# Row maxima turned in fp32 before they are split, in a fused two-layer attention kernel

## What was changed

For SELF, TensorE transposes the 128x8 fp32 maxima; VectorE then splits the 8x128 result in PSUM into three bf16 parts, and each part is loaded by its own DMA once made. GpSimd's residual of SELF's first half waits for the shift. The turn of the normalised rows (job "hT") and the projections behind it move to later slots in L0's first half, and the turn in CROSS's first half with the first two early projections.

```diff
-    for t, kind in ((0, "oT"), (2, "out"), (4, "hT"), (6, "k"), (8, "q")):
+    for t, kind in ((0, "oT"), (2, "out"), (5, "hT"), (7, "k"), (9, "q")):
         near(3, t).smalls.append(Job(kind, L0, 0))
-    near(3, 10).loads += [("queries", 4), ("queries", 5)]
+    near(3, 11).loads += [("queries", 4), ("queries", 5)]
...
-    near(11, 4).smalls.append(Job("hT", CROSS, 0))
+    near(11, 5).smalls.append(Job("hT", CROSS, 0))
...
-        near(11, 5 + i).smalls.append(early[i])
+        near(11, 7 + 2 * i).smalls.append(early[i])
...
-        max_parts = sb("max_parts", [P, NPART * MAX_ROWS], BF16)
-        max_rows = sb("max_rows", [NPART * MAX_ROWS, P], BF16)
+        max_rows = sb("max_rows", [MAX_ROWS, NPART, P], BF16)
...
 load_max_rows, SyncE, SELF:
-                    sp.wait_ge(*job.use.read)
-                    d = queries[PR:PR + NPART, unit.slot, part * PH:(part + 1) * PH, :]
-                    dst = bass.AP(tensor=d.tensor, offset=d.offset, ap=[list(d.ap[0]), [P, MAX_ROWS], [1, P]])
-                    sp.dma_start(dst, max_rows[0:NPART * MAX_ROWS, :]).then_inc(job.loaded_at[0], 16)
+                    for k, made in enumerate((job.first_at, job.second_at, job.use.read)):
+                        sp.wait_ge(*made)
+                        d = queries[PR + k:PR + k + 1, unit.slot, part * PH:(part + 1) * PH, :]
+                        dst = bass.AP(tensor=d.tensor, offset=d.offset, ap=[list(d.ap[0]), [P, MAX_ROWS], [1, P]])
+                        sp.dma_start(dst, max_rows[:, k, :]).then_inc(job.loaded_at[0], 16)
...
 GpSimd, job "out":
-                            if job.st is not SELF or job.half:
+                            if job.by_act:
+                                pool.wait_ge(shift_made, 1)
+                            else:
                                 pool.wait_ge(*job.hat_at)
...
 split_maxima, VectorE (its step 0, the reduction into neg_max, stays):
-                        nc.vector.tensor_copy(max_parts[:, 0:n], neg_max[:, :]).then_inc(max_first.sem, 1)
-                        nc.vector.tensor_tensor(neg_max[:, :], neg_max[:, :], max_parts[:, 0:n], ALU.subtract).then_inc(max_rest.sem, 1)
-                        nc.vector.tensor_copy(max_parts[:, n:2 * n], neg_max[:, :]).then_inc(max_second.sem, 1)
-                        nc.vector.tensor_tensor(max_parts[:, 2 * n:3 * n], neg_max[:, :], max_parts[:, n:2 * n], ALU.subtract).then_inc(max_ready.sem, 1)
...
 small, VectorE, job "max", SELF:
-                            nc.vector.tensor_copy(max_rows[:, :], b[0:NPART * MAX_ROWS, 0:P]).then_inc(use.read[0], 1)
+                            x = b[0:MAX_ROWS, 0:P]
+                            nc.vector.tensor_copy(max_rows[:, 0, :], x).then_inc(max_first.sem, 1)
+                            dve.wait_ge(*job.first_at)
+                            nc.vector.tensor_tensor(x, x, max_rows[:, 0, :], ALU.subtract).then_inc(max_rest.sem, 1)
+                            dve.wait_ge(*job.rest_at)
+                            nc.vector.tensor_copy(max_rows[:, 1, :], x).then_inc(max_second.sem, 1)
+                            dve.wait_ge(*job.second_at)
+                            nc.vector.tensor_tensor(max_rows[:, 2, :], x, max_rows[:, 1, :], ALU.subtract).then_inc(use.read[0], 1)
...
 work, TensorE, job "max", SELF:
-                            mm = nc.tensor.matmul(b[0:NPART * MAX_ROWS, 0:P], max_parts[:, :], ident_b[:, :], start=True, stop=True)
+                            mm = nc.tensor.transpose(b[0:MAX_ROWS, 0:P], neg_max[:, :], ident[:, :])
```

More of the change, by code:

```diff
@@ L529, in build @@
         max_ready = signal("max_parts_ready")
+        max_first, max_rest, max_second = signal("max_row_first_part"), signal("max_row_rest"), signal("max_row_second_part")
         rest_step = signal("projection_rest")
@@ L603, in build @@
                 if job.kind == "max":
-                    job.loaded_at = max_loaded[job.of.unit.slot * NPASS + job.of.part].next(1 if job.of.st is SELF else NPAR)
+                    job.loaded_at = max_loaded[job.of.unit.slot * NPASS + job.of.part].next(NPART if job.of.st is SELF else NPAR)
+                    if job.of.st is SELF:
+                        job.first_at, job.rest_at, job.second_at = max_first.next(), max_rest.next(), max_second.next()
                     max_at[job.of.n] = job
@@ L649, in build @@
         y_stored = sem("y_stored")
-        max_step, max_first = signal("max_negated"), signal("max_first_part")
-        max_rest, max_second = signal("max_rest"), signal("max_second_part")
+        max_step = signal("max_negated")
         recip_made = signal("reciprocals_made")
@@ L827, in load_max_rows @@
                     unit, part = job.of.unit, job.of.part
-                    sp.wait_ge(*job.use.read)
                     if unit.st is not SELF:
+                        sp.wait_ge(*job.use.read)
                         n = 2 * PB * HT
@@ L1212, in split_maxima @@
                         nc.vector.tensor_reduce(neg_max[:, :], part_max[:, one.n % 2, 0:n * one.st.NCH].rearrange("p (r c) -> p r c", c=one.st.NCH),
-                                                AX.X, ALU.max, negate=True).then_inc(max_step.sem, 1)
+                                                AX.X, ALU.max, negate=True).then_inc((max_ready if one.st is SELF else max_step).sem, 1)
                     if one.st is not SELF:
@@ L1224, in split_maxima @@
                         return
-                    if step == 1:
-                        dve.wait_ge(*max_step.next())
-                        nc.vector.tensor_copy(max_parts[:, 0:n], neg_max[:, :]).then_inc(max_first.sem, 1)
-                    if step == 2:
-                        dve.wait_ge(*max_first.next())
-                        nc.vector.tensor_tensor(neg_max[:, :], neg_max[:, :], max_parts[:, 0:n], ALU.subtract).then_inc(max_rest.sem, 1)
-                    if step == 3:
-                        dve.wait_ge(*max_rest.next())
-                        nc.vector.tensor_copy(max_parts[:, n:2 * n], neg_max[:, :]).then_inc(max_second.sem, 1)
-                    if step == 4:
-                        dve.wait_ge(*max_second.next())
-                        nc.vector.tensor_tensor(max_parts[:, 2 * n:3 * n], neg_max[:, :], max_parts[:, n:2 * n], ALU.subtract).then_inc(max_ready.sem, 1)
                 def add_mask(slot, c):
@@ L1352, in _ @@
                     adds = list(slot.masked) if slot.step else []
-                    steps = [(split, k) for k in range(5 if split.st is SELF else 3)] if split else []
+                    steps = [(split, k) for k in range(1 if split.st is SELF else 3)] if split else []
                     steps += [(norm, k) for k in (0, 1, 2, None, 3)] if norm else []
@@ L1381, in _ @@
                     if split and (split.st is SELF or not slot.step):
-                        for k in range(5 if split.st is SELF else 3):
+                        for k in range(1 if split.st is SELF else 3):
                             split_maxima(split, k)
```

## What the kernel has to compute

```python
def layer0(x, ctx):                  # 16 heads of 16, 512 queries, 1601 keys
    xn, kvn = rmsnorm(x, gq), rmsnorm(ctx, gkv)
    q, k, v = heads(xn @ wq.T), heads(kvn @ wk.T), heads(kvn @ wv.T)
    attn = softmax(einsum('bshd,bkhd->bhsk', q, k) * 16 ** -0.5)
    return xn + merge(attn @ v) @ wo.T + bo

def layer1(x, ctx, mask):
    h = layernorm(x, attn_ln_w, attn_ln_b)
    x = x + mha(h, h, q_w, q_b, k_w, v_w, v_b, o_w, o_b, mask=mask)   # self, 512 keys
    h = layernorm(x, cross_ln_w, cross_ln_b)
    x = x + mha(h, ctx, cq_w, cq_b, ck_w, cv_w, cv_b, co_w, co_b)     # cross, 1601 keys
    h = layernorm(x, mlp_ln_w, mlp_ln_b)
    return x + gelu(h @ fc1_w.T + fc1_b) @ fc2_w.T + fc2_b

return layer1(layer0(x, ctx), ctx, mask)     # all float32
```

## The kernel as it stood

| what | value |
|---|---|
| time, median of 2 runs | 556.78 us (555.37 to 558.19) |
| profiled execution | 558.95 us, span 557.2 us on the slowest core, 545.1 us on the fastest |
| busy: TensorE / VectorE / ScalarE / GpSimd | 89% / 71% / 66% / 19% |
| first cast of the maxima (L1227), 8 of them | 172 ns least, 1037 ns median, 1107 ns most |
| each of its three followers (L1230, L1233, L1236) | 166 to 170 ns median |
| copy of the turned parts (L1264), 8 of them | 273 ns median |
| the shift of the normalisation (L1315), 1 of it | 1218 ns |

### Its profile

One profiled execution on the slowest core, in us unless ns is written; L12 is line 12 of the kernel. 1 busy time (PEld: TensorE's weight loads), 2 busy tenths in 40 slices (PEclk: granted clock), 3 DMA queues, 4 the chain that ended last, 5 costly groups with the idle time before them and its releaser, 6 DMA issues. The chain is left out here.

```text
span 557.2 us, 11432 instructions; the slowest of 8 cores (545.1 to 557.2 us)
## 1 busy us (share of the span) xinstructions
PE 493.6 (89%) x4133; PEld 231.0 (41%) x4133; DVE 394.6 (71%) x966; ACT 366.0 (66%) x645; POOL 108.4 (19%) x126
## 2 busy tenths in 40 slices
PE   3688999999999988896888878799999999989898
PEld 3554334343333433463343543333343333334476
DVE  2547768999999843265999956887889999971130
ACT  2552067988989868641577667156789999976821
POOL 5300020100591010023455535110100000010010
PEclk9998589999999999998899979976999999998999
DMA  7067762304300003236122001074000000000000
GB/s 212 8 139 116 91 168 57 61 3 135 138 1 3 1 2 92 83 105 124 35 67 43 16 21 30 1 109 137 1 27 24 2 1 1 3 1 1 2 19 19
DMA packets 30162, 29.23 MB, mean 52 GB/s; under 512 B 5252, under 2 KB 26741, under 8 KB 30101
## 3 DMA queue, kind: packets, MB, share of 16 engines
q1 hardware_dynamic: 28861, 27.73, 21.1%
q10 hardware_dynamic: 1248, 0.79, 0.8%
HBM read 21.71 MB, written 6.42 MB: 51 GB/s over the span
## 5 line engine op out<-in xcount | busy, mean ns | idle before, releaser
L1419 ACT ACTIVATE probs<-psum,score_scale 128x512 f32<-128x512 f32 (+1 forms) x416 | 252.2, 695 | 42.3 <-PE psum L1625 41.0
L1197 DVE TENSOR_REDUCE part_max<-psum 128x1 f32<-128x401 f32 (+1 forms) x512 | 256.4, 564 | 30.6 <-PE psum L1675 30.0
L1707 PE MATMUL psum<-probs,values_ctx 128*17 128x256 f32 (+1 forms) x1664 | 133.5, 394 | 1.3 <-ACT probs L1419 1.3
L1675 PE MATMUL psum<-keys_l,queries 48*128 48x401 f16 (+1 forms) x256 | 76.3, 360 | 5.4 <-DVE part_max L1197 2.5
L1675 PE MATMUL psum<-keys_cross,queries 48*128 48x401 f16 (+1 forms) x265 | 74.7, 352 | 6.5 <-DVE part_max L1197 3.4
L1625 PE MATMUL psum<-queries,keys_cross 50*128 50x256 f16 (+1 forms) x416 | 52.9, 283 | 3.8 <-ACT probs L1419 2.9
L1625 PE MATMUL psum<-queries,keys_l 50*128 50x256 f16 (+1 forms) x416 | 50.9, 275 | 4.0 <-ACT probs L1419 2.6
L981 POOL TENSOR_TENSOR probs<-probs,masks 128x512 f32<-128x512 f32 x32 | 40.7, 1272 | 45.5 <-ACT probs L1425 45.5
L1007 POOL TENSOR_TENSOR t_rstd<-t_spread,neg_half 128x2 f32<-128x2 f32 x6 | 4.2, 707 | 231.0 <-DVE t_spread L1308 231.0
L1675 PEld LDWEIGHTS psum<-keys_cross,queries 48*128 48x128 f16 x265 | 22.3, 96 | 62.8 <-DVE part_max L1197 39.7
L1707 PEld LDWEIGHTS psum<-probs,values_ctx 128*17 128x17 f32 (+1 forms) x1664 | 28.1, 96 | 48.4 <-issue 41.9
(11 more groups left out here) (155 smaller groups left out, 555.8 us busy)
## 6 DMA issues: line engine op xcount, KB each, us to landing
keys_cross<-k_parts_cross SPq DMA_DIRECT2D x12, 200.1 KB, 4.8
masks<-in_L_xattn_fc_w SPq DMA_DIRECT2D x2, 1024.0 KB, 13.0
keys_cross<-in_ctx_T SPq DMA_DIRECT2D x2, 800.5 KB, 7.6
probs<-in_ctx SPq DMA_DIRECT2D x3, 512.0 KB, 9.3
queries<-q_parts_self SPq DMA_DIRECT2D x24, 64.0 KB, 2.4
k_parts_L<-mask_parts SPq DMA_DIRECT2D x6, 200.5 KB, 5.0
k_parts_cross<-keys_self SPq DMA_DIRECT2D x6, 200.5 KB, 3.3
keys_l<-k_parts_L SPq DMA_DIRECT2D x6, 200.1 KB, 7.2
```

The source lines that it names most:

```text
L1197: op = nc.vector.tensor_reduce(dst, bank(use)[:, 0:cw], AX.X, ALU.max)
L1419: nc.scalar.activation(weights_of(c), bank(use)[0:r], ACT.Exp, scale=score_scale[0:r, SC[one.st]:SC[one.st] + 1]).then_inc(use.read[0], 1)
L1675: mm = nc.tensor.matmul(bank(use)[:, 0:cw], queries_h[e * PW:e * PW + KP, unit.slot, b, qt * P:(qt + 1) * P], keys(st)[e * PW:e * PW + KP, ...
L1707: last = nc.tensor.matmul(o_ps[32 * j:32 * j + VH, part * HQ:(part + 1) * HQ], values(st)[0:r, unit.g, t, one.head(j), :], probs[0:r, of.n ...
```

## A guess before measuring

The prediction took VectorE to set the pace in the self-attention stage and summed 4.5 (split) + 1 (shift) + 1 (last stage's turns) + 0.5 (first stage's) = 7 us: 556.8 becomes 550 us, range 545.5 to 555.5.

## Measured

Change in run time: -1.6%.

The changed kernel took 549.09 us (median of 11 runs) against 558.09 us for the kernel before (median of 10). The ratio is 0.9844, 95% interval 0.9811 to 0.9877: 1.56% or 8.7 us faster (0.0156 x 558.09), with 6.9 to 10.5 us inside the interval. The profiled executions took 558.95 and 552.14 us.

A forecast was written before the change was run, and what follows sets the result against it.

The forecast's parts named there:

- VectorE sets the pace in the self-attention stage: Self-attention stage: VectorE is busy 9.73 of 10 us, against TensorE 8.70 and ScalarE 7.81, so its time is counted.
- TensorE's wait of 1.29 us for the parts: Self-attention stage: this wait goes too, but VectorE was busy during it, so nothing is added.
- The split: Eight self-attention passes: about 2.0 us each becomes about 1.2, freeing 5 to 6 us, counted as 4.5.
- The shift: Self-attention stage, once: 1.22 us beside GpSimd's residual should become 0.2 behind it, a gain of 1 us.
- The later turns in the last attention stage: Last stage: turns and first large projection starved ScalarE for 2.72 us; spaced out, they give perhaps 1 us.
- The later turns in the first stage: First stage: the same turns as in the last stage, moved later, give perhaps 0.5 us.
- The way to the other side: Self-attention: three late loads delay the next pass's scores, 2 us in each of eight, near 566 us; slower by over 2%: 0.03.

## Afterwards

### Why the prediction was right

The main cause of the gain of 1.56% (8.7 us, 6.9 to 10.5) is that VectorE, which sets the pace of the masked self-attention stage, is no longer held by GpSimd in the split of the maxima. There a cast of 128x8 numbers took 1.10 us while GpSimd added masks beside it, and 0.17 us without that. In the kernel before, five of the eight casts and one last subtraction were held so, on every core. With the old split kept as it was and GpSimd's addition made to wait until it was done, every cast took 0.17 us; the four middle passes of the stage (a pass is the time from one reduction of part maxima to the next) fell from 35.3 to 31.6 us, and the pass behind them from 13.0 to 12.3 at full clock. The new split alone gave the same 31.6 and 12.3. With GpSimd waiting, VectorE's busy time in a pass fell by 0.93 us, just the hold. The ratio to before was 0.9935 (0.9895 to 0.9974) with this wait alone, and with the new split alone 0.9926 (0.9893 to 0.9958). With the old split, this wait and the rest of the change it was 0.9855 (0.9785 to 0.9926), against 0.9844 (0.9811 to 0.9877) for the change itself. So the new split gains because, with an input in PSUM, it is not held; the runs show no net gain of its own in its operations or its place.

The forecast was 550 us, 7 us or 1.2% below the 556.8 us it started from; the measured time is 549.09 us, 1.56% below. It was right in its main terms, missed one small term, and left out the clock. That the two times lie within 1 us is in part luck: the kernel before was measured 1.3 us above that start, the term that failed was small, and the clock gave something that had not been counted. Point by point:

- That VectorE sets the pace in the self-attention stage was right. It was busy 9.73 of 10 us, and three additional copies of 0.67 us a pass, for which neither TensorE's transpose nor the loads wait, lengthened a pass by 0.6 us. They kept the PSUM bank longer too, but TensorE waited for that only once, for 0.4 us.
- That TensorE's wait of 1.29 us for the parts adds nothing was right. With GpSimd waiting instead, TensorE still waited 4.1 us for them in the stage, and the middle passes were as short as without any wait for them (31.6 us for four, 35.3 before). In the changed kernel TensorE's transposes waited 2.1 us.
- The split was priced at 4.5 us, out of 0.7 to 0.8 us for each of eight passes; eight times that is 5.6 to 6.4 us, where 5 to 6 was written. Alone it gave 3.7 us in the four middle passes and 0.7 in the last, 4.4 us at full clock. That the sizes meet is in part luck. Its four operations took 1.22 us of VectorE's time, as priced, and the held split 2.0; but the four middle passes grew shorter by 0.9 us and the last by 0.7, not all eight. The second pass, held too but below full clock, took 8.3 us before and 8.6 after; the first varies too much from core to core to be compared (6.8 to 9.3 us).
- The shift was priced at 1.0 us. With GpSimd's residual waiting for it and nothing else, it fell from 1.22 to 0.16 us, and the interval that holds it from 13.0 to 11.9 us on the cores at full clock.
- The later turns in the last attention stage were priced at 1 us and gave 1.1: the stretch that holds them fell from 39.3 to 38.2 us in every kernel that has them, alone or not. The row behind that price was misleading: ScalarE's wait of 2.72 us behind the first projection stood on a core whose TensorE was granted 0.67 there, and was 1.14 us on the six cores at full clock. The timing of the turns alone, ratio 1.0016 (0.9983 to 1.0050), is too coarse to show this.
- The later turns in the first stage, priced at 0.5 us, gave nothing. This step failed: at full clock the stretch that holds them took 43.8 us before and 44.1 with them, in the changed kernel as with the turns moved alone, so they cost 0.3 us. The gain had been carried over from the last stage without a row of the first. Windows of that stretch, of the kernel before and then of the changed one, on the same core at full clock (busy us of TensorE, its weight loads, VectorE, ScalarE and GpSimd, then the granted clock):

```profile
185.16:228.97 43.81, 37.67 (x369) 15.64 (x369) 18.93 (x44) 34.62 (x61) 1.99 (x2) 1.00 0.17 47
```

```profile
181.06:225.19 44.13, 37.56 (x369) 15.57 (x369) 19.02 (x44) 34.81 (x61) 1.99 (x2) 1.00 0.15 39
```

And of the last stage's stretch, on the same core:

```profile
476.67:515.94 39.27, 33.60 (x358) 13.78 (x359) 14.64 (x37) 31.46 (x56) 1.97 (x2) 1.00 0.01 2
```

```profile
473.21:511.43 38.22, 33.38 (x358) 13.70 (x359) 14.65 (x37) 31.56 (x55) 1.97 (x2) 1.00 0.01 2
```

The limit is not what tells the two apart: before, TensorE was busy 86% of either stretch and ScalarE about 80%. Nor were the moves alike. In the first stage the turn and the two projections behind it each went one slot later and kept their distance of two slots; in the last stage the two projections had hung in neighbouring slots and were moved two apart. ScalarE's waits for other engines add up to 9.2 us before and 9.3 after in the first, and to 7.8 and 6.7 us in the last. So what gained there may be the spacing and not the later turn. No run varied the spacing alone, so this is argued and not shown.

- The way to the other side, late loads of the rows, did not happen. The three loads of a split are issued in 1.98 us where one took 0.72, and the pass behind them is not later: the middle intervals are 31.6 us in four with three loads, and 31.6 with the old split and one, once GpSimd waits.
- The term that the forecast did not have is TensorE's clock. The terms above, 3.7, 1.8 (0.7 of it the split's, 1.1 the shift's) and 1.1, add up to 6.5 us at full clock (before rounding), less the 0.3 lost in the first stage. In the interval that holds the normalisation the clock fell to half on 5 of 8 cores before, behind a stretch in which TensorE was busy 0.92 of 3.60 us; a core that fell took 13.6 to 15.0 us, the others, behind the same stretch, 13.0. With the split's hold and the shift's hold both gone, the interval took 11.2 us (11.7 with the three added copies) and no core fell, in the changed kernel nor in two others without either hold (24 traces of cores). With one of the two left, 2 to 4 of 8 fell, and with both left and the later turns 7 of 8. Likewise 2 of 8 fell at the end of the last attention stage (40.9 us, not 39.3), and none in the four kernels with the later turns. As the kernel's time is that of the slowest core, this can make up the rest of the 8.7 us. Where the spans of all cores are on record (304 before, 72 after), the quickest took 542.7 us before and 537.1 after, 5.6 us less, and the median one 549.5 and 542.0, 7.5 less: the slower cores gained more, as they would if they fell less often. The places are shown; that they are all of the difference is not, as 6.5 us lies just below the interval of the timing (6.9 to 10.5) and no run set the clock.

The hold is what the Trainium skill describes in "SBUF — State Buffer", section "Who interferes with whom": VectorE and GpSimd share a pair of SBUF ports, which one instruction has to itself until it ends; a copy or cast between SBUF tensors may want it, and so does an instruction with two SBUF inputs against a GpSimd instruction that reads SBUF. The trace agrees: the cast ended 0.03 us after GpSimd's addition (304.37 and 304.34 us), the shift with its two SBUF inputs took 1.22 us beside the residual, and the reduction into neg_max, which began together with the addition, took 0.16 us.

### What to carry to other kernels

Compare the least and the median duration of each small instruction on the engine that sets the pace: a cast of 128x8 with 172 ns least and 1037 ns median is not slow, it is held, and the timeline names the neighbour. Then either let the neighbour wait, if it has idle time (one wait on GpSimd took 4.4 us off this stage at full clock), or read the data where the neighbour doesn't reach. And carry no gain from one stage to another without a row of the second: moving turns and projections later gave 1.1 us in one stage and cost 0.3 us in the other, though the engines were equally full in both. Look at the granted clock beside each row that a price is taken from: one wait was 2.72 us where the clock had fallen and 1.14 us where it had not.

### What was not expected

- A wait of TensorE that is off the pace-setting chain can still cost by the clock behind it: granted 0.53 in 318.60 to 322.20 us after a stretch of 0.92 us busy in 3.60, and 1.00 where it had been busy 1.69 of 3.00. It doesn't always: three of the eight cores kept 1.00 behind the same 0.92 us.
- A wait added to GpSimd was worth as much as a rewritten split: the four middle passes took 31.6 us with either, and the pass behind them 12.3 at full clock. GpSimd had the time, as its two additions then ran back to back in 2.60 us.
- The subtraction with one input in PSUM and one in SBUF was not held: 0.29 us at 302.68 us, inside GpSimd's addition of 301.91 to 303.18. With both inputs in SBUF, the last subtraction of the old split took 1.15 us once.
- Splitting 8 partitions of 128 out of PSUM costs 0.27 to 0.29 us an operation, 128 partitions of 8 in SBUF 0.17 us. Turning the data first is the dearer form of the two, by about 0.2 us of VectorE's time a pass, as long as nothing holds the other; the passes were as short with it all the same.
- Three independent copies of 8x128 in PSUM, with no wait between them, took 0.67 us together, though each is listed with 0.28 us.
